# GELU experts on nine tiles of their own tokens in place of every token through every expert

## What was changed

The GELU layer gets a router of its own (`gelu_router`). It stores the normalised rows to DRAM, counts the tokens of each expert, gives every token a slot (expert by expert, each expert's share rounded up to whole tiles of 128 slots, nine tiles in all), and turns the slots into an index list for the gather (`source`), one for the store (`target`) and the expert of each tile (`expert`). `gelu_experts` then works tile by tile: rows gathered by index, turned to columns, first product against the weights of the tile's expert (weights as the moving operand, chosen by a register), GELU, six transposes, second product with the bias as a seventh product of one row, copy to `y`, store by index to one row per token. Empty slots store to 128 spare rows. At the end all rows are read back and added to `h` once. The weight preparation on VectorE stays in the expert stage, before and between the tiles' own work; the clearing of two buffers that it needs moves to the router stage. The four loads of the next layer's experts are issued together after the last tile's product.

```diff
@@ weight_buffers, load_expert
-    k.w1 = [k.sb(f"w1_{n}", [KC + 1, 2, 1024], F32, c) for n in range(GROUP)]
-    k.w2 = [k.sb(f"w2_{n}", [128, 6, D], F32, c) for n in range(GROUP)]
+    k.w1_all = k.sb("w1", [KC + 1, GROUP, 2, 1024], F32, c)
+    k.w2_all = k.sb("w2", [128, GROUP, 6, D], F32, c)
+    k.b2_row = k.sb("gelu_b2", [1, GROUP, D], F32, c)
+    k.w1 = [k.w1_all[:, n, :, :] for n in range(GROUP)]
+    k.w2 = [k.w2_all[:, n, :, :] for n in range(GROUP)]
...
+    if ffn.b2 is not None:
+        eng.dma_start(k.b2_row[0:1, n, :], a[ffn.b2][bass.ds(e, 1), :]).then_inc(k.w_in[n], 16)
...
@@ router, run_experts, gated_bias: removed
...
@@ gelu_layer
+GELU_TILES = 4 + (B * S - 4) // 128
+def gelu_router(nc, k, rows, source, target, expert):
+    NEVER, TAKEN, TOOK, PAD = 3.0e38, -3.0e38, -2.0e38, -1.0e38
+    E, T = 4, GELU_TILES
+    lane_1, tile_n = k.slot_consts[:, 0:128], k.slot_consts[:, 128:128 + T]
+    spare, lane_0, upto = k.slot_consts[:, 128 + SW_TILES:129 + SW_TILES], k.slot_consts[0:R, 129 + SW_TILES:130 + SW_TILES], k.slot_consts[0:R, 130 + SW_TILES:]
+    gw = k.gate_w[1]
+    with ExitStack() as c:
...
+        with stage(nc, "logits", "dve_done", "masked", "counted", "laned", "mapped", "listed", "cleared") as \
+                (block, logits, dve_done, masked, counted, laned, mapped, listed, cleared):
+            @block.sync
+            def _(sp):
+                move_rows(sp, k.gelu_rows.rearrange("(p t) d -> p t d", p=R), k.xn[:, :, :], k.gelu_out)
+            @block.tensor
+            def _(pe):
+                mm = nc.tensor.matmul
+                for t in range(NT):
+                    own = k.ps[0:R, 0, t * E:(t + 1) * E]
+                    mm(own, k.xt[0:KC, 0, t * R:(t + 1) * R], gw[0:KC, 0, :], start=True, stop=False)
+                    ins = mm(own, k.xt[0:KC + 1, 1, t * R:(t + 1) * R], gw[0:KC + 1, 1, :], start=False, stop=True)
+                ins.then_inc(logits, 1)
+                pe.wait_ge(masked, 1)
+                mask_ = mask[:, :, :].rearrange("p t e -> p (t e)")
+                mm(k.ps[:, 2, 0:NT * E], k.ones[0:R, :], mask_, start=True, stop=True).then_inc(counted, 1)
+                mm(k.ps[0:R, 1, 0:NT * E], upto, mask_, start=True, stop=False)
+                for back in range(1, NT):
+                    ins = mm(k.ps[0:R, 1, back * E:NT * E], k.ones[0:R, 0:R], mask_[:, 0:(NT - back) * E], start=False, stop=(back == NT - 1))
+                ins.then_inc(counted, 1)
+                for t in range(NT):
+                    pe.wait_ge(laned, t + 1)
+                    ins = mm(k.ps[:, 3, 0:2 * T], lanes[:, t, :], marks[:, t, :, :].rearrange("p w f -> p (w f)"), start=(t == 0), stop=(t == NT - 1))
+                ins.then_inc(mapped, 1)
+            @block.gpsimd
+            def _(pool):
+                nc.gpsimd.memset(k.qa_wqk[:, :, :, :, :], 0.0).then_inc(cleared, 1)
+                nc.gpsimd.memset(k.qa_round[:, :], ROUND).then_inc(cleared, 1)
+                pool.wait_ge(cleared, 2)
+                pool.wait_ge(k.gelu_out, ROW_INC)
+                pool.wait_ge(listed, 1)
+                for m in range(4):
+                    pool.indirect_dma_start(rows[:, m, :], None, k.gelu_rows, bass.IndirectOffsetOnAxis(ap=source[:, m:m + 1], axis=0)
+                                            ).then_inc(k.gelu_got[m], 16)
+            @block.vector
+            def _(dve):
+                V = nc.vector
+                step = Steps(dve, dve_done)
...
+                step.start(V.memset(best[:, :, :], NEVER))
+                step(V.memset(lg[:, :, :], PAD))
+                dve.wait_ge(logits, 1)
+                step(V.tensor_copy(lg[:, :, 0:E], k.ps[0:R, 0, 0:NT * E].rearrange("p (t e) -> p t e", t=NT)))
+                for t in range(NT):
+                    step.start(V.max(top8[:, t, :], lg[:, t, :]))
+                step.wait()
+                step(V.tensor_copy(best[:, :, 0], top8[:, :, 0]))
+                for t in range(NT):
+                    step.start(V.match_replace(mr[:, t, :], best[:, t, :], lg[:, t, :], TAKEN))
+                step.wait()
+                V.tensor_scalar(mask[:, :, :], mr[:, :, 0:E], TOOK, None, ALU.is_lt).then_inc(masked, 1)
+                dve.wait_ge(masked, 1)
+                dve.wait_ge(counted, 1)
+                step(V.tensor_reduce(need[:, :], k.ps[:, 2, 0:NT * E].rearrange("p (t e) -> p e t", t=NT), AX.X, ALU.add))
+                step(V.tensor_scalar(need[:, :], need[:, :], 63.5, 1.0 / 128, ALU.add, ALU.mult))
+                step(V.tensor_scalar(need[:, :], need[:, :], ROUND, ROUND, ALU.add, ALU.subtract))
+                step.start(V.tensor_copy(upto_e[0][:, 2:3], need[:, 0:1]))
+                step(V.tensor_tensor(upto_e[0][:, 3:2 + E], need[:, 1:E], need[:, 0:E - 1], ALU.add))
+                step(V.tensor_tensor(upto_e[1][:, 2:2 + E], upto_e[0][:, 2:2 + E], upto_e[0][:, 0:E], ALU.add))
+                upto_n = upto_e[1][:, 2:2 + E]
+                step(V.tensor_tensor(first[:, :], upto_n, need[:, :], ALU.subtract))
+                dve.wait_ge(counted, 2)
+                step(V.scalar_tensor_tensor(place[:, :, :], first[0:R, :].unsqueeze(1).broadcast_to([R, NT, E]), 128.0,
+                                            k.ps[0:R, 1, 0:NT * E].rearrange("p (t e) -> p t e", t=NT), ALU.mult, ALU.add))
+                step(V.tensor_tensor(place[:, :, :], place[:, :, :], mask[:, :, :], ALU.mult))
+                step(V.tensor_reduce(slot[:, :], place[:, :, :], AX.X, ALU.add))
+                step(V.tensor_scalar(tile_of[:, :], slot[:, :], 1.0 / 128, -129.0 / 256, ALU.mult, ALU.add))
+                step(V.tensor_scalar(tile_of[:, :], tile_of[:, :], ROUND, ROUND, ALU.add, ALU.subtract))
+                step.start(V.scalar_tensor_tensor(lane_of[:, :], tile_of[:, :], -128.0, slot[:, :], ALU.mult, ALU.add))
+                step(V.tensor_tensor(marks[:, :, 0, :], tile_n[0:R, :].unsqueeze(1).broadcast_to([R, NT, T]),
+                                     tile_of[:, :].unsqueeze(2).broadcast_to([R, NT, T]), ALU.is_equal))
+                step(V.tensor_scalar(marks[:, :, 1, :], marks[:, :, 0, :], lane_0, None, ALU.mult))
+                for t in range(1, NT):
+                    step.start(V.tensor_scalar(marks[:, t, 0, :], marks[:, t, 0, :], float(t + 1), None, ALU.mult))
+                step.wait()
+                for t in range(NT):
+                    V.tensor_scalar(lanes[:, t, :], lane_16[:, :], lane_of[:, t:t + 1], None, ALU.is_equal).then_inc(laned, 1)
+                step(V.tensor_tensor(past[:, :, :], upto_n[0:1, :].unsqueeze(1).broadcast_to([1, T, E]),
+                                     tile_n[0:1, :].unsqueeze(2).broadcast_to([1, T, E]), ALU.is_le))
+                step(V.tensor_reduce(past_n[:, :], past[:, :, :], AX.X, ALU.add))
+                step.start(V.tensor_scalar(expert[:, :], past_n[:, :], float(E - 1), None, ALU.min))
+                dve.wait_ge(mapped, 1)
+                step(V.tensor_copy(t_plus_1[:, :], k.ps[:, 3, 0:T]))
+                step(V.scalar_tensor_tensor(row[:, :], k.ps[:, 3, T:2 * T], float(NT), t_plus_1[:, :], ALU.mult, ALU.add))
+                V.tensor_scalar(source[:, :], row[:, :], -1.0, 0.0, ALU.add, ALU.max).then_inc(listed, 1)
+                step(V.tensor_scalar(empty[:, :], t_plus_1[:, :], 1.0, 1.0, ALU.min, ALU.subtract))
+                step(V.tensor_scalar(empty[:, :], empty[:, :], spare, None, ALU.mult))
+                dve.wait_ge(listed, 1)
+                step(V.tensor_tensor(target[:, :], source[:, :], empty[:, :], ALU.add))
+def gelu_experts(nc, k, a, rows, source, target, expert_of):
+    T, F, HC = GELU_TILES, 384, 6
+    ffn, following = FFN[1], FFN[2]
+    with ExitStack() as c:
+        xT = [k.sb(f"ge_xT{n}", [KC + 1, 2, 128], F32, c) for n in range(2)]
+        g = [k.sb(f"ge_g{n}", [128, 2, F], F32, c) for n in range(2)]
+        hT = [k.sb(f"ge_hT{n}", [128, HC, 128], F32, c) for n in range(2)]
+        y = [k.sb(f"ge_y{n}", [128, D], F32, c) for n in range(4)]
+        back = k.sb("ge_back", [R, NT, D], F32, c)
+        with stage(nc, "ones_in", "turned", "xT_out", "up_ready", "gelu_done", "h_turned", "hT_out", "y_ready", "y_out", "back_in", "added", "prepared", "sized",
+                   "summed", "sum_taken") as (block, ones_in, turned, xT_out, up_ready, gelu_done, h_turned, hT_out, y_ready, y_out, back_in, added, prepared, sized, summed, sum_taken):
+            @block.sync
+            def _(sp):
+                for n in range(4):
+                    sp.wait_ge(k.gelu_sent[n], 16 * len(range(n, T, 4)))
+                move_rows(sp, back[:, :, :], k.gelu_sums[0:B * S, :].rearrange("(p t) d -> p t d", p=R), back_in)
+                sp.wait_ge(y_ready, T)
+                for n in range(GROUP):
+                    sp.sem_clear(k.w_in[n])
+                    load_expert(sp, k, a, following, n, n)
+            @block.gpsimd
+            def _(pool):
+                for n in range(2):
```

(231 more changed lines are left out.)

## The program it belongs to

```python
def _L1_ffn_ref(x, Wg, bg, W1, b1, W2, b2):
    B, T, E = (2, 256, 192)
    H = 768
    N_EXP = 4
    gate_logits = jnp.einsum('bte,en->btn', x, Wg) + bg
    top = jnp.argmax(gate_logits, axis=-1)
    h = jax.nn.gelu(jnp.einsum('bte,neh->nbth', x, W1) + b1[:, None, None, :], approximate=False)
    y = jnp.einsum('nbth,nhe->nbte', h, W2) + b2[:, None, None, :]
    onehot = jax.nn.one_hot(top, N_EXP, dtype=x.dtype)
    out = jnp.einsum('nbte,btn->bte', y, onehot)
    return out
...
h = h + _L1_ffn_ref(_layernorm(h, axis=-1), L1_ffn_Wg, L1_ffn_bg, L1_ffn_W1, L1_ffn_b1, L1_ffn_W2, L1_ffn_b2)
h = h + _L2_attn_ref(_layernorm(h, axis=-1), ...)
```

## The kernel as it stood

| what | us |
|---|---|
| median of 3 runs | 2081.57 |
| the profiled execution, its own time | 2083.92 |
| its span in the profile | 2082.1 |
| busy in the span: TensorE / VectorE / ScalarE / GpSimd | 1445.4 / 1267.7 / 788.5 / 486.7 |
| GELU router stage, first to last work | 1229.7 to 1237.5 |
| expert stage | 1238.4 to 1342.1 |
| of it, VectorE's weight preparation up to the sum in `ta_size` | 1239.9 to 1251.4 |
| bias stage | 1343.9 to 1349.5 |
| TensorE busy, and granted clock, 1229 to 1238 | 4.61 of 9.00, 0.50 |
| TensorE busy, and granted clock, 1238 to 1343 | 103.20 of 105.00, 0.98 |

### Profiler output for the unedited kernel

The page is one execution under the profiler, slowest core; times in us unless marked ns, Lnnn a source line. Parts: engine busy times, 40 slices in busy tenths (PEclk is TensorE's granted clock), DMA queues, the critical chain, the costliest instruction groups (busy, mean ns, idle before and its releaser), DMA issues. The chain is left out here.

```text
span 2082.1 us, 29433 instructions
## 1 busy us (share of the span) xinstructions
PE 1445.4 (69%) x7404; PEld 997.7 (48%) x7404; DVE 1267.7 (61%) x6154; ACT 788.5 (38%) x2507; POOL 486.7 (23%) x846
## 2 busy tenths in 40 slices
PE   4678888888888888844899559842212378455885
PEld 3355555555555555533566348732212368234563
DVE  3267777777777777756455341259879522566443
ACT  0234444444444444410222112158768311253452
POOL 6211121221222111200465200001011023100485
PEclk8689999999999999965899769965555579655897
DMA  4610000000000000042233500200000013700144
GB/s 89 148 65 2 2 2 2 2 2 2 2 2 2 2 2 2 2 125 56 36 48 47 125 0 23 69 0 1 0 0 0 1 51 100 200 1 11 32 56 63
DMA packets 64367, 71.58 MB, mean 34 GB/s; under 512 B 14173, under 2 KB 54091, under 8 KB 64037
## 3 DMA queue, kind: packets, MB, share of 16 engines
q1 hardware_dynamic: 47679, 52.11, 10.0%
q0 software_dynamic: 15424, 16.30, 5.3%
q10 hardware_dynamic: 1102, 1.35, 0.2%
HBM read 56.25 MB, written 13.48 MB: 33 GB/s over the span
## 5 line engine op out<-in xcount | busy, mean ns | idle before, releaser
L957 PE MATMUL ps<-idle 128*128 128x512 bf16 x1536 | 393.1, 383 | 1.6 <-PEq L67 1.6
L929 POOL TENSOR_TENSOR ttt_pz<-ttt_z,g_row 126x64 f32<-126x64 f32 x336 | 119.1, 354 | 630.2 <-DVE ttt_z L1117 623.3
L1012 ACT ACTIVATE ttt_junk_a<-ttt_z 126x65 f32<-126x65 f32 x336 | 87.0, 259 | 431.5 <-DVE ttt_z L1117 431.5
L997 PE MATMUL ps<-ttt_q,ttt_lhs 126*126 126x65 f32 x672 | 143.2, 295 | 103.3 <-ACT ttt_lhs L1019 80.2
L957 PEld LDWEIGHTS ps<-idle 128*128 128x128 bf16 x1536 | 155.3, 110 | 108.0 <-issue 6.8
L997 PEld LDWEIGHTS ps<-ttt_q,ttt_lhs 126*126 126x126 f32 x672 | 100.5, 188 | 183.8 <-ACT ttt_lhs L1019 183.0
L1117 DVE SCALAR_TENSOR_TENSOR ttt_z<-ps,z 126x64 f32<-126x64 f32 x336 | 97.7, 291 | 139.9 <-PE ps L999 139.9
L999 PE MATMUL ps<-ttt_zw,ttt_lhs 126*126 126x65 f32 x672 | 146.6, 300 | 0.3
L1019 ACT ACTIVATE ttt_lhs<-inner,ttt_r 126x126 f32<-126x126 f32 x320 | 128.1, 400 | 5.2 <-DVE ttt_r L1046 0.2
L2464 PE MATMUL ps<-qa_vb,qa_pt 111*111 111x16 bf16 x216 | 24.2, 243 | 147.4 <-ACT qa_pt L2534 147.4
L999 PEld LDWEIGHTS ps<-ttt_zw,ttt_lhs 126*126 126x126 f32 x672 | 100.4, 189 | 32.7 <-DVE ttt_zw L1057 0.5
(11 more groups left out here) (623 smaller groups left out, 3534.5 us busy)
## 6 DMA issues: line engine op xcount, KB each, us to landing
swiglu_w<-in_L_ffn_mlp_w_dram SPq DMA_DIRECT2D x16, 576.0 KB
w<-in_L_ffn_W_dram SPq DMA_DIRECT2D x8, 768.0 KB
swiglu_w<-in_L_ffn_mlp_w_dram SPq DMA_DIRECT2D x2, 2304.0 KB
w<-in_L_ffn_W_dram SPq DMA_DIRECT2D x8, 576.0 KB
gn_w<-in_L_ffn_fc_w_dram SPq DMA_DIRECT2D x16, 288.0 KB, 9.0
gn_w<-in_L_ffn_fc_w_dram SPq DMA_DIRECT2D x1, 4608.0 KB, 26.4
w<-in_L_ffn_W_dram SPq DMA_DIRECT2D x8, 384.0 KB
ttt_rows<-outr SPq DMA_DIRECT2D x102, 5.2 KB
```

The lines of the kernel that those rows point to most:

```text
L929: G.tensor_tensor(pz[:, 0:HD], z, g2_row[:, :], ALU.mult).then_inc(pz_ready, 1)
L957: mm(k.ps[:, 1, :], k.idle[:, 0:128], k.idle[:, :], start=True, stop=True)
L997: mm(z_bank, lhs[:, :], q_[:, :], start=True, stop=False)
L1012: nc.scalar.activation(junk_a[:, :], zs[:, 0:HD + 1], ACT.Square, scale=HD ** -0.5, accum_out=v[:, :]).then_inc(v_ready, 1)
```

## Measured

Run time went down by 1.3%.

The kernel after takes 2055.68 us, the median of 4 runs (2053.82 to 2057.63), against 2081.97 us for the kernel before beside it (4 runs, 2081.52 to 2084.61): 26.3 us less, a ratio of 0.9871 with a 95% interval of 0.9854 to 0.9888. The forecast was 2052 us, 2043 to 2064.

A forecast was written before the change was run, and what follows sets the result against it. TensorE was taken as the GELU layer's limit. Router 19, start 12, steady 48 and tail 12.3 us sum to 91 us against 120.7, 29 us saved, giving 2052 us, range 2043 to 2064.

The forecast's parts named there:

- That TensorE limits the layer before: GELU layer before the change: TensorE busy almost without a gap at full clock, from 1238.4 to 1342.1 us.
- what the layer loses the end gains: GELU layer, 120.7 us before: nothing else overlaps it, so its predicted saving of 29 us shortens the whole kernel.
- lead-in: Start of the tiles: 12 us before the steady pace, with VectorE preparing weights for 11.5 us before its first tile copy.
- steady part: About 8 remaining tiles at TensorE's pace: 46 us, plus 2 us for register loads and stalls.
- The pace of a tile: Each tile in the GELU layer: 5.8 us of TensorE passes and transposes, at 0.85 ns per column.
- Router and first gather: GELU router to gathered rows: 19 us, from the SiLU layer's 20.5, with fewer choices but a longer VectorE chain.
- Store and read-back: Layer's tail, last result's copy to rows read back: 10 us with one scatter and one read, from SiLU's 13.1.
- 1 us from the addition to the next stage: Layer's end: 1 us to the next stage, after 1.3 us for the addition.
- The sum: GELU layer after the change: 19 + 12 + 48 + 12.3 = 91 us, against 120.7 before.
- The way to the other side: Tile links fail to overlap, TensorE falls to 1.2 GHz: layer 143 us, kernel 2104 us; slower given 0.04.

## Afterwards

### Why the prediction was right, and where a term missed

- **That TensorE limits the layer before, and that what the layer loses the end gains.** Right. With two of the four experts left out of the kernel before, its products took 53.0 instead of 103.2 us, 25.1 us for each expert, and the kernel 2036.75 us against 2081.69. In the change the layer lost 25.2 us and the span 26.3 us (2082.1 to 2055.8); from the layer's end to the program's end it is 731.7 us in both.
- **The main cause of the 26.3 us: fewer passes on TensorE.** 24 pairs of an expert and a tile of 111 tokens took 103.2 us; nine tiles of 128 slots take 63.5 us, lead-in included, 39.7 us less. A pair cost 4.3 us and a tile costs 6.13 in the steady part, but there are nine in place of 24. With each tile's products computed twice a tile took 11.38 us instead of 6.13, the layer 47.4 us more and the kernel 2103.0 us, over the kernel before, with TensorE busy 90.94 of 92 us of that part. So the tiles' pace is TensorE's. Of the 39.7 us the longer router with its gather took back 9.0 and the end of the layer 5.5, of which 4.6 are a barrier that waits for weight loads.
- **The pace of a tile.** 5.8 us were worked out from the duration of one 192-column pass before; it is 6.13. The timeline has two idle gaps of 0.23 us a tile in the weight loads, before the one-row bias product and before the next tile's first product; for stalls of this kind the forecast had 2 us in all. The whole steady part, stalls included, was put at 48 us and took 49.5.
- **Router and first gather.** 19 us were taken from the 20.5 of the later SiLU layer, which already gathers rows by index; it took 17.7.
- **Lead-in.** 12 us were taken up to the steady pace, from the 11.5 us in which VectorE prepares weights of later layers before its first copy for a tile; it took 14.0, and that preparation was not what it waited for. It ended at 1257.30 us, and VectorE then sat idle for 1.94 us until TensorE's transposes were there. The first copy of columns waited until 1249.09 us for two small fills of ones that GpSimd did only behind four gathers, 2.1 us after the transposes that it reads had ended, and the first tile's first product ran mostly at the half clock: 4.5 us from its start to that of the second tile's, which took 2.6 (granted 0.67 over the lead-in). With the fills moved ahead of the gathers the lead-in was 12.7 us. So the 12 us were near for another reason than the one given.
- **Store and read-back.** 10 us were taken, between the last result's copy and the rows read back; it took 7.3. The store was issued at 1310.46 us and the read at 1312.81. The Trainium skill, "DMA: Bandwidth & Descriptors", section "Anatomy of one DMA — SWDGE (gpsimd) path", puts the fixed part of a DMA issued by GpSimd at about 2 us, most of it the receipt of the write. On the size the trace agrees, with a median of 2.3 us from issue to landing for the stores by index; what that time is made of, no run here shows.
- **The step that failed: 1 us from the addition to the next stage.** It was 5.6 us. The forecast carried over the gap of the kernel before (0.95 us), which stands behind the bias stage, where SyncE issues nothing; there each expert's loads were issued as that expert ended, the last two just before the bias stage, at whose start TensorE had waited 2.23 us. The change issues all eight loads (two for each of four experts) behind the read-back; SyncE got rid of them only at 1322.84 us, one of them taking 3.58 us, and the barrier waits for SyncE too: the next statistics began 1.2 us behind the last issue, here and in two other kernels with the loads in that place. With these loads moved into the attention behind the layer the gap was 0.97 us and the kernel took 2052.04 us.
- **The sum.** 91.3 us for the layer, measured 95.5: the barrier (+4.6) and the lead-in (+2.0) against router (-1.3) and read-back (-2.7), the steady part +1.5. The 2052 us thus missed 2055.68 by 3.7 us, inside the range of 2043 to 2064. That the miss is so small is in part luck: 8.2 us too little on one side met 4.0 us too much on the other, and 1.2 us came from ahead of the layer.
- **The way to the other side,** tiles whose links don't overlap at 12.5 us each, didn't come: in the steady part TensorE was busy 48.85 of 50 us at the full clock of 2.4 GHz.

1.2 us of the span's difference lie ahead of the layer and aren't put down to the change: the layer before it in the program, channel attention, began 1.1 us later, and yet the GELU router began 1.2 us earlier. Its first products took 15.9 us in the kernel after and 18.7 before, at a granted clock of 0.76 in the kernel after (1186 to 1212 us) and of 0.68 before (1185 to 1213 us). But they took 15.9 us also in the kernel before with two experts left out, which is the same up to there, so such a difference comes without the change too. What raised the clock no run here shows.

### What to carry to other kernels

Where TensorE is busy without a gap, count the passes that the routing makes needless, and set against them what the routed form adds in series on both sides: here 39.7 us won, 14.5 us given back, 9.0 of it in the router's chain of small operations with the gather and 4.6 at a barrier behind weight loads. The store and the read-back took about the time of the bias stage that they replaced. Then ask which queue issues bulk loads at the end of a stage: a barrier waits for the issue of a load even where nobody needs the data yet, so such loads belong into a stage that is longer than their issue (in the attention behind the layer they were issued from 1327.88 to 1335.08 us, while its work went on past 1344). Fills and other small work of the engine that issues the gathers go ahead of the gathers; here that took 1.3 us off the lead-in in one profile, and the whole time doesn't show it.

### What the runs showed of the hardware that was not expected

- The issue of a load is not always short. The first of the eight loads of the next layer took 0.33 us on SyncE's queue, the seventh 3.58 us with the ones before still being moved (231 GB/s from 1318 to 1322 us). With the loads moved into the attention the third took 2.26 us and the seventh 1.99. What held them up no run here shows. In the three profiles that had all eight behind the read-back, issuing them took from 6.8 to 9.1 us (1316.96 to 1323.75 with the fills early, 1313.72 to 1322.84 in the kernel after), and the gap at the barrier was from 3.3 to 5.6 us.
- Nearly the same instructions ahead of the layer (the changed kernels issue four more small loads there) brought its start to anywhere between 1225.5 and 1233.1 us in six profiles. So a term of 2 us is read from the layer's own rows and not from one run's total.
